# One stage for the middle norm and the feed-forward products, with units that alternate between the two tiles of a pair

## The diff under test

Norm and feed-forward products become one stage. Ahead of the first unit lie the norm of block 0 and the residuals and statistics of block 1. The units then go through the blocks with both hidden tiles of a pair in turn (block 0 even, block 0 odd, block 1 even, ...), and the two units of blocks 0, 1 and 2 in the first pair are three windows, in which the rest of the norm of the next blocks is done. The four products with `w_down` of an odd unit are split: two behind unit `odd + 1`, two behind unit `odd + 2`. The gate and up accumulators have one bank each where they had two, the output accumulators two banks where they had four, the turned tiles two each. GpSimd no longer writes low parts of the normalized tiles; VectorE writes them all. The hidden weights have three slots. The weights of hidden tile 0 are loaded at the end of the mixer, and the loop is written out.

```diff
...
                         sp.wait_ge(s["wolo"], 2 * pair + 2)
                         load_wo(pair + 1)
+            sp.wait_ge(s["whi"], NJ)
+            sp.wait_ge(s["wlo"], NJ)
+            sp.wait_ge(s["par"], NJ)
+            sp.dma_start(wst[:, 0:2 * E], d["w_ffn"][0]).then_inc(s["w"], 16)
+            sp.wait_ge(s["w"], 16 * NJ)
...
-def phase_norm(nc, d, g):
+def phase_norm_ffn(nc, d, g, out):
...
+        PAIR = 2 * NT
+        PAIRS = NM // 2
+        WSLOTS = 3
+        wst = g.stage[:, 0:2 * E]
+        whi = sb("f_whi", [P, WSLOTS, 2 * E], F32R)
...
+        pg = bank("f_pg")
+        pu = bank("f_pu")
+        po = [bank(f"f_po{i}") for i in range(2)]
+        ph = [bank(f"nm_h{i}") for i in range(2)]
+        pt = [ctx.enter_context(nc.psum_tensor(f"nm_t{i}", [P, KE, P], F32)) for i in range(2)]
+        pv = po[0][:, 0:2 * TT].rearrange("p (t n) -> p t n", n=2)
...
+        def unit(k):
+
+            return k // PAIR * 2 + k % 2, k % PAIR // 2
+
+        def there(k):
+            return 0 <= k < FUNITS
+
+        def products(k):
+
+            odd, first = (k - 2, 2) if k % 2 else (k - 1, 0)
+            if not there(odd):
+                return []
+            return [(odd, CP * (odd // 2) + m, CP * unit(odd)[1] + m, m) for m in (first, first + 1)]
+
+        def split_at(k):
+
+            if k % PAIR == 3 and k // PAIR + 1 < PAIRS:
+                return k // PAIR * 2 + 2
+            if k % PAIR == PAIR - 1 and k // PAIR + 1 < PAIRS:
+                return k // PAIR * 2 + 3
+            return NM
+
+        def complete(k):
+
+            tb = (k - (FUNITS - PAIR + 3)) // 2
+            return tb if k % 2 and 0 <= tb < NT else None
...
         @block.sync
         def _(sp):
...
             load_wo(0)
...
+            load_w(1)
+            for pair in range(PAIRS - 1):
+                load_w(2 * pair + 2)
+                sp.wait_ge(s["wohi"], 2 * pair + 2)
+                sp.wait_ge(s["wolo"], 2 * pair + 2)
+                load_wo(pair + 1)
+                load_w(2 * pair + 3)
...
+        @block.gpsimd
+        def _(pool):
...
+            def split_w(m):
+                pool.wait_ge(s["whi"], m + 1)
+                nc.gpsimd.tensor_tensor(wlo[:, m % WSLOTS], wst, whi[:, m % WSLOTS].bitcast(F32), ALU.subtract).then_inc(s["wlo"], 1)
+
+            for n in range(4):
+                sums(n)
+            split_w(0)
+            for n in range(4, 8):
+                sums(n)
+            split_w(1)
+            for n in range(8, TT):
+                sums(n)
+            for m in range(2, NM):
+                split_w(m)
+
+        @block.tensor
+        def _(pe):
+            def project(k, part, out):
+                m, tb = unit(k)
+                return split_matmuls(nc, out, whi, wlo, g, lambda x, c: x[:, m % WSLOTS, E * part + P * c:E * part + P * (c + 1)],
+                                     lambda h, c: h[:, c, TBW * tb:TBW * tb + TBW])
+
+            def old(n):
+
+                if n >= TT:
+                    return
+                pe.wait_ge(s["sum"], n + 1)
+                wait(pe, s["x"], n - 1)
+                for c in range(KE):
+                    mm = nc.tensor.transpose(ph[n % 2][:, P * c:P * c + P], hsum[:, n % 8, c, :], g.ident[:])
+                mm.then_inc(s["H"], 1)
+
+            def back(n):
+
+                pe.wait_ge(s["n"], n + 1)
+                wait(pe, s["lo"], n - 1)
+                for c in range(KE):
+                    mm = nc.tensor.transpose(pt[n % 2][:, c, :], g.acc[:, n, P * c:P * c + P], g.ident[:])
+                mm.then_inc(s["B"], 1)
+
+            pe.wait_ge(s["one"], 1)
+            for n in range(TT):
+                mm = nc.tensor.matmul(pv[:, n, :], g.sqa[:].rearrange("p t n -> p (t n)")[:, P * n:P * n + P], ones[:],
+                                      start=True, stop=True)
+            mm.then_inc(s["pv"], 1)
+            for n in range(6):
+                old(n)
+            for n in range(3):
+                back(n)
+            old(6)
+            back(3)
+            old(7)
+            for k in range(FUNITS + 2):
+                n = CP * (k // 2) + CP
+                in_window = k < 2 * WINDOWS
+                if there(k):
+                    m, tb = unit(k)
+                    if k < 2 * NT:
+                        pe.wait_ge(s["lo"], CP * tb + CP)
+                    if k % PAIR < 2:
+                        pe.wait_ge(s["whi"], m + 1)
+                        pe.wait_ge(s["wlo"], m + 1)
+                    wait(pe, s["sg"], k)
+                    project(k, 0, pg[:]).then_inc(s["Ag"], 1)
+                    if in_window and k % 2 == 0:
+                        back(n)
+                        back(n + 1)
+                    if in_window and k % 2 == 1:
+                        back(n + 3)
+                        old(n + 6)
+                        old(n + 7)
+                    wait(pe, s["y"], k)
+                    project(k, 1, pu[:]).then_inc(s["Au"], 1)
+                    if in_window and k % 2 == 0:
+                        old(n + 4)
+                        old(n + 5)
+                        back(n + 2)
+                for odd, at, n, m in products(k):
+                    pair = odd // PAIR
+                    pe.wait_ge(s["yhi"], odd + 1)
+                    pe.wait_ge(s["ylo"], odd + 1)
+                    pe.wait_ge(s["wohi"], pair * 2 + 2)
+                    pe.wait_ge(s["wolo"], pair * 2 + 2)
+                    wait(pe, s["acc"], at - 1)
+                    cols = slice(P * m, P * m + P)
+                    for e in range(2):
+                        for a, b in ((0, wohi), (1, wohi), (0, wolo)):
+                            mm = nc.tensor.matmul(po[m % 2][:], ys[a][:, (odd - 1 + e) % 4, cols], b[pair % 2][:, e, :],
+                                                  start=(e == 0 and a == 0 and b is wohi), stop=(e == 1 and b is wolo))
+                    mm.then_inc(s["po"], 1)
+
         @block.scalar
         def _(act):
...
+            split_w(0)
+            act.wait_ge(s["rms"], 1)
...
+            split_w(1)
+            new(2)
+            new(3)
+            for k in range(FUNITS):
+                window = k // 2 + 1
+                n = CP * window
+                if k < 2 * WINDOWS and k % 2 == 0:
+                    take_root(mid, window)
+                    scaled(mid, n, "n")
+                    scaled(mid, n + 1, "n")
+                if k < 2 * WINDOWS and k % 2 == 1:
+                    new(n + 2)
+                for tb in range(NT):
+                    if complete(k - 1) == tb:
+                        take_root(last, tb)
+                    if complete(k - 2) == tb:
+                        for t in tiles_of(tb):
+                            scaled(last, t, "n_act")
+                gate(k)
+                if k < 2 * WINDOWS and k % 2 == 0:
+                    new(n)
+                    scaled(mid, n + 2, "n")
+                    new(n + 1)
+                    scaled(mid, n + 3, "n")
+                if k < 2 * WINDOWS and k % 2 == 1:
+                    new(n + 3)
+                if k % PAIR < 2:
+                    pair, e = k // PAIR, k % PAIR
+                    act.wait_ge(s["wo"], pair * 16 + 16)
+                    wait(act, s["po"], PAIR * 2 * (pair - 1))
+                    nc.scalar.activation(wohi[pair % 2][:, e], wost[:, e], ACT.Copy).then_inc(s["wohi"], 1)
+                if split_at(k) < NM:
+                    wait(act, s["Au"], k)
+                    split_w(split_at(k))
+                round_y(k)
...
         @block.vector
         def _(dve):
...
+            def residual(n):
+
+                dve.wait_ge(s["H"], n + 1)
+                stt(g.acc[:, n, :], g.acc[:, n, :], rrs[:, n:n + 1], ph[n % 2][:], ALU.mult, ALU.add).then_inc(s["x"], 1)
+                dve.wait_ge(s["x"], n + 1)
+                nc.vector.bn_stats(mid.st[:, n, :], g.acc[:, n, :]).then_inc(mid.s_st, 1)
+
+            def low(n):
+                dve.wait_ge(s["hi"], n + 1)
+                tt(tile(g.hlo, n), pt[n % 2][:], tile(g.hhi, n).bitcast(F32), ALU.subtract).then_inc(s["lo"], 1)
+
+            def multiply(k):
+                dve.wait_ge(s["Au"], k + 1)
+                dve.wait_ge(s["sg"], k + 1)
+                wait(dve, s["yhi"], k - 1)
+                wait(dve, s["ylo"], k - 1)
+                tt(y[:, k % 2], sg[:, k % 2], pu[:], ALU.mult).then_inc(s["y"], 1)
+
+            def low_y(k):
+                dve.wait_ge(s["yhi"], k + 1)
+                wait(dve, s["po"], CP * ((k - 4) // 2 + 1))
+                tt(ys[1][:, k % 4], y[:, k % 2], ys[0][:, k % 4].bitcast(F32), ALU.subtract).then_inc(s["ylo"], 1)
...
+            for n in range(4):
+                residual(n)
+            variance(mid, 0)
+            scales(mid, 0)
+            for n in range(4):
+                residual(n + 4)
+                low(n)
+            variance(mid, 1)
+            scales(mid, 1)
+            for k in range(FUNITS + 2):
```

(305 more changed lines are left out.)

64 lines of the change are left out of this document (1 added, 63 removed).

## The program it belongs to

```python
h = tok(x)                                   # state-space convolution over tokens
h = layernorm(h + mixer(h))                  # the middle norm
h = layernorm(h + ffn(h))                    # the last norm

def ffn(x):                                  # 2048 tokens x 512, hidden 2048
    gate = einsum('bsd,hd->bsh', x, w_gate)
    up = einsum('bsd,hd->bsh', x, w_up)
    return einsum('bsh,dh->bsd', silu(gate) * up, w_down)
```

## Where the time went without the edit

| | |
|---|---|
| median of 3 runs | 2015.32 us (2013.34 to 2017.77) |
| profiled execution | 2014.05 us |
| its span | 2012.3 us |
| TensorE busy | 1875.0 us (93%) |
| VectorE busy | 1376.3 us (68%) |
| ScalarE busy | 688.4 us (34%) |
| mean granted TensorE clock | 0.981 |

### One profiled run, no edit

One profiled execution on the slowest core, in us unless ns is written; L12 is line 12 of the kernel. 1 busy time (PEld: TensorE's weight loads), 2 busy tenths in 40 slices (PEclk: granted clock), 3 DMA queues, 4 the chain that ended last, 5 costly groups with the idle time before them and its releaser, 6 DMA issues. The chain is left out here.

```text
span 2012.3 us, 34408 instructions
## 1 busy us (share of the span) xinstructions
PE 1875.0 (93%) x12980; PEld 1513.9 (75%) x12980; DVE 1376.3 (68%) x2185; ACT 688.4 (34%) x1119; POOL 562.5 (28%) x394
## 2 busy tenths in 40 slices
PE   0687999999999999999999999999689999999997
PEld 0455778887887888788788878877568888888885
DVE  8856888788888888888888888787733333333336
ACT  1755433333333333333343333333331112111214
POOL 5751332332233233233332332332510000000000
PEclk9998999999999999999999999999789999999999
DMA  1612111111111111111211211200010001000102
GB/s 42 138 45 81 53 52 48 49 55 48 50 51 52 50 50 43 60 50 39 64 50 38 65 50 38 60 32 17 11 51 13 21 31 31 21 21 21 31 1 84
DMA packets 51999, 90.85 MB, mean 45 GB/s; under 512 B 15760, under 2 KB 16656, under 8 KB 51728
## 3 DMA queue, kind: packets, MB, share of 16 engines
q1 hardware_dynamic: 51856, 88.90, 14.4%
HBM read 74.72 MB, written 5.77 MB: 40 GB/s over the span
## 5 line engine op out<-in xcount | busy, mean ns | idle before, releaser
L918 POOL TENSOR_TENSOR M<-Z,G 128x512 f32<-128x512 f32 x128 | 164.5, 1285 | 815.9 <-DVE Z L858 815.9
L873 DVE SCALAR_TENSOR_TENSOR cv<-ph,par_j,cv 128x506 f32<-128x506 f32 (+2 forms) x384 | 285.4, 743 | 15.1 <-ACT cv L805 6.0
L420 PE MATMUL pg<-hhi,whi 128*128 128x512 f32 x512 | 212.8, 416 | 0.0
L420 PE MATMUL ph<-hhi,whi 128*128 128x512 f32 x512 | 201.1, 393 | 5.6 <-DVE wlo L836 3.7
L1326 DVE TENSOR_TENSOR f_y<-f_sg,f_pu 128x512 f32<-128x512 f32 x64 | 44.0, 688 | 233.5 <-PE f_pu L420 229.0
L420 PE MATMUL pg<-hhi,wlo 128*128 128x512 f32 x512 | 201.3, 393 | 0.0
L420 PE MATMUL ph<-hhi,wlo 128*128 128x512 f32 x512 | 200.6, 392 | 0.0
L420 PE MATMUL ph<-hlo,whi 128*128 128x512 f32 x512 | 200.1, 391 | 0.0
L420 PE MATMUL pg<-hlo,whi 128*128 128x512 f32 x512 | 199.8, 390 | 0.0
L805 ACT ACTIVATE cv<-ph,par_j 128x512 f32<-128x512 f32 x128 | 99.7, 779 | 254.7 <-PE ph L420 254.7
L823 ACT ACTIVATE hs<-cv 128x512 f32<-128x512 f32 x128 | 80.8, 631 | 281.2 <-DVE cv L873 281.2
(11 more groups left out here) (220 smaller groups left out, 3965.2 us busy)
## 6 DMA issues: line engine op xcount, KB each, us to landing
dec<-decay SPq DMA_DIRECT2D x256, 128.0 KB, 2.9
stage<-in_w_mix SPq DMA_DIRECT2D x32, 516.0 KB, 4.2
Vs<-V SPq DMA_DIRECT2D x64, 128.0 KB, 2.3
wost<-in_w_out SPq DMA_DIRECT2D x16, 512.0 KB, 3.7
stage<-in_w_ffn SPq DMA_DIRECT2D x16, 512.0 KB, 3.4
f_wost<-in_w_down SPq DMA_DIRECT2D x8, 512.0 KB, 3.5
out<-acc SPq DMA_DIRECT2D x3, 1024.0 KB, 4.2
x<-in_x SPq DMA_DIRECT2D x1, 1024.0 KB, 4.9
```

The source lines that it names most:

```text
L420: mm = nc.tensor.matmul(out, w_of(w, k), h_of(h, k), start=(k == 0 and n == 0), stop=(k == KE - 1 and n == 2))
L873: stt(cv[:, :, late:], projected[:, :, 0:H - late], par[:, j % 4, tap:tap + 1], cv[:, :, late:], ALU.mult, ALU.add).then_inc(s["conv"], 1)
L918: tt(M[:], Z[:], g.G[:, CP * tb:CP * tb + CP, :].unsqueeze(1).to_broadcast([P, 2, CP, CHUNK]), ALU.mult).then_inc(s["M"], 1)
```

## A guess before measuring

TensorE was taken to bound the feed-forward stage from its first product, its 522 us of products staying. Net 5 us from the norm and 4 us from the tail gave 9 us less, 2006 us; predicted 2007 us, range 1996 to 2018.

## Measured

New time over old: 0.9972, so close to no change.

The changed kernel takes 2009.34 us (median of 6 runs, 2006.76 to 2011.49), the kernel before beside it 2014.71 us: ratio 0.9972, interval 0.9960 to 0.9984. The span of the profiled execution is 2007.7 us, before 2012.3 us.

A forecast was written before the change was run, and what follows sets the result against it.

The forecast's parts named there:

- the tail: End of the feed-forward stage: the 4.34 us wait for the last unit's low part nearly goes, with its slow restart; net 4 us.
- the overlap: Norm ahead of the feed-forward products: first product 30 us earlier, most given back in three windows; net 5 us gained.
- The head: Norm ahead of the first product: only block 0 and block 1's residuals remain, first product at 1441.5, 30 us earlier.
- The windows: Three windows among the first units: turning twenty tiles on TensorE costs about 13 us, TensorE's waits 12 us.
- slow case: Windows: gaps hold TensorE's clock down, 43 us of products take half as long again, time near 2020 us; slower 0.18.
- The waits: Windows: TensorE waits for low parts behind a unit's multiply and for late scales, 3 to 5 us each, 12 in all.

## Looking back

### Why the prediction was right, and where it was off

The main cause of the 5.4 us is the tail, through the order of the units, not the overlap that the change is built around. With the old norm whole ahead of the first product and only the alternating feed-forward stage behind it, the kernel took 0.9971 of the time before, the full change 0.9972.

The forecast added 5 us for the overlap and 4 us for the tail. The overlap gave 0.7 and the tail 5.0. So the mechanism held for the tail alone; that the time still lay near the forecast, 5.4 us less where 8 were named, is partly luck, since more than half of the sum rested on a step that failed.

- **The head** was put at 30 us earlier for the first product. It is 29.1 us (56.3 to 27.2 us from the stage's start).
- **The windows** (the first pair's units of blocks 0 to 2, with the rest of the norm between their products) were put at 25 us given back, 13 for turning tiles and 12 for TensorE's waits, net 5 us gained. They gave back 28.4, net 0.7. The turning took 10.0 us (from the first transpose of each run of them to the next product) and the waits 10.9, both less than put. The term that failed was missing: the forecast took every product at 2.72 us and kept the clock for its slow case only. The granted clock did fall there (0.75 to 0.91 in four stretches of 10 us, 0.65 in the stretch of the first product), and the windows' products took 53.7 us in place of 43.5; 2.6 of these 10.2 the kernel before also pays at its first product, so 7.6 us are the change's own, of which about 6 lie in products with matmuls at half clock. With matmuls that do nothing put into the waits the clock stood at 1.00 behind the first of them, and the ratio fell from 0.9972 to 0.9941, about 6 us. The trace shows 4.6 us of it between the first product and unit 6, the first behind the windows; 1.7 of these lie in the first product, ahead of the filling, so the filling's own share there is about 3 us.
- **The slow case** was added up wrongly: half as long again of 43 us is 22 us on top of 2006, near 2028 us and not 2020. The products came out a quarter longer.
- **The waits** were rightly traced to VectorE's reaching the low parts and residuals only behind a unit's multiply. With this work put ahead of the multiply, and nothing left out, the kernel took 1999.36 us, 0.9922 of before: as much again as the change had gained, and more. Of the 9.1 us that it saved between the first product and unit 6, 4.4 were waits and 4.5 were products, fewer of which ran at the lower clock.
- **The tail** was put at 4 us and is 5.0: behind the point where TensorE would be done without waits, 15.8 us before and 10.8 after. The forecast named one cause, the last unit's low part made behind the sums and statistics of the block before. Putting that alone back cost 2.3 us of the time; making it early in the kernel before, and nothing else, saved 2.2 us. Both are small beside the spread of the runs (some 4 to 5 us from lowest to highest), but the profiled executions say the same: counted from the stage's start, one ends 2.4 us later and the other 2.4 us earlier. The other half is the spacing of the blocks. When the last up product was done before, at 1985.64, ScalarE had just normalized an earlier block and still had a load of its function table and the last `silu` ahead of it, and the last multiply began 2.0 us late:

```profile
1985.69 1.28 ACT L1274 ACT_TABLE_LOAD   x1
...
1987.67 0.69 DVE L1326 TENSOR_TENSOR f_y<-f_sg,f_pu 128x512 f32<-128x512 f32 x1 [4.46 <-ACT f_sg L1274]
```

With the low part early in the kernel before, the chain that ended last still runs over this normalization, this load and this multiply. With two units between finished blocks the multiply begins at once (1989.04, behind the product's end at 1989.01). TensorE's wait is then 3.1 in place of 4.3 us even with the low part late, and its restart takes 5.8 in place of 7.3 us. The spacing was not tried apart from the split of the output products, which came with it.

### What to carry to other kernels

When work is moved under a stage that keeps one engine full, count what it does to that engine there: its own instructions, the waits it brings, and a slower clock behind them; here these took back 28.4 of 29.1 us. Then look at the order on the engine that feeds the waits: work that can be done while that engine waits for a product belongs ahead of the instruction that needs the product. And test each part of a combined change by itself, since the part that pays may be the one that was not meant to.

### What the runs showed of the hardware

TensorE's clock fell to its lower level (1.2 GHz) behind waits of only 1.6 to 3.2 us with products ahead of them and short transposes or products behind, and the products behind them ran up to most of their length at half clock: 4.66 us for 12 matmuls against 2.77. With matmuls in the waits of the windows it stayed at 1.00. The Trainium skill, "TensorE: Matmul & The Clock Gate", section "What's actually happening", says that the clock is released by activity and is throttled by default; the two sets of rows agree. The same wait did not always find the same clock: behind 2.16 us ahead of the first product, the product took 4.57 us in the changed kernel and 2.85 us in the run with the filled waits, whose work up to there is the same.

Some of VectorE's short instructions for the scales of block 1 took up to 1.2 us each while GpSimd added tiles; the same ones for block 2, with GpSimd idle, took 0.16 to 0.18 us. Timeline of the changed kernel:

```profile
1441.84 8.65 POOL L1116 TENSOR_TENSOR nm_hsum<-hhi,hlo 128x512 f32<-128x512 f32 x7
...
1445.63 1.21 DVE L990 TENSOR_TENSOR nm_inv<-nm_inv,nm_root 128x4 f32<-128x4 f32 x1
1446.87 1.21 DVE L991 TENSOR_SCALAR nm_inv<-nm_inv 128x4 f32<-128x4 f32 x1
...
1471.25 0.16 DVE L990 TENSOR_TENSOR nm_inv<-nm_inv,nm_root 128x4 f32<-128x4 f32 x1
```

The Trainium skill, "SBUF — State Buffer", section "Who interferes with whom", says that a VectorE instruction with two inputs in SBUF contends with a GpSimd instruction that reads SBUF, and that one of them blocks; the TENSOR_TENSOR rows, which have two such inputs, agree. The TENSOR_SCALAR row has one such input, so this statement does not reach it. No run moved GpSimd's work alone, so the cause is not shown by an experiment.
